# Similarity three rows behind the turns, GpSimd's splits reordered, and the last product of weights ahead of the graph's spread

## The edit

TensorE turns the first four rows, and then row m + 4 right after the similarity of row m. The reads of the ladder in `guess` become tensor_scalar with an accumulated output. GpSimd splits the products of W_lang ahead of the graph's low parts, once the last kept rows are summed. ScalarE makes the high parts of W_V ahead of the search, all four high parts of x ahead of the last row's search, and copies each product one step earlier. `product(2, 0)` is finished behind the degrees, and `product(2, 3)`, with its high and low parts, comes ahead of the spread, in another bank.

```diff
-        AHEAD, LAG = 2, 2
+        AHEAD, LAG = 2, 3
-        M_BANK = [bank[7], bank[3], bank[4], bank[0]]
+        M_BANK = [bank[7], bank[3], bank[4], bank[7]]
...
-            for n in range(NB + LAG):
-                if n < NB:
-                    turn_x(n // G, n % G)
-                if n >= LAG:
-                    similarity(n - LAG)
+            for n in range(G):
+                turn_x(0, n)
+            similarity(0)
+            similarity(1)
+            turn_x(1, 0)
+            similarity(2)
+            turn_x(1, 1)
+            turn_x(1, 2)
+            for n in range(LAG, NB):
+                similarity(n)
+                if n + LAG + 1 < NB:
+                    turn_x((n + LAG + 1) // G, (n + LAG + 1) % G)
...
+                if n == 2 * T + 3:
+
+                    eng.wait_ge(prod_used, 2 * T + 1)
...
+            count_found()
             product(2, 0, triangle=False, some=range(2))
-            count_found()
-            product(2, 0, triangle=False, some=range(2, T))
 
             eng.wait_ge(prod_used, 2 * T)
             eng.wait_ge(adj_made, 2)
             xw(0, 0)
             degrees()
+            product(2, 0, triangle=False, some=range(2, T))
             xw(0, 1)
             product(2, 1, triangle=False, some=range(2))
             spread_degrees()
             product(2, 1, triangle=False, some=range(2, T))
             product(2, 2, triangle=False)
+            product(2, 3, triangle=False)
...
             for b in ROWS:
                 mix(2, 0, b)
-            product(2, 3, triangle=False)
-            eng.wait_ge(prod_used, 2 * T + 3)
+            eng.wait_ge(prod_used, 3 * T)
             turn_h(0, 0)
...
             split_hi(NGA - 1, 3)
+            split_w_hi(2, range(T))
...
             count_signs(0, bound_of(0, STEPS), STEPS)
-            split_w_hi(2, range(T))
             split_w_hi(3, range(T))
...
-            x_split(0, 0)
-            x_split(0, 1)
+            for b in ROWS:
+                x_split(0, b)
             deviation(3)
+            copy_product(GRAV, 0)
             count_signs(3, bound_of(3, 0), 0)
-            x_split(0, 2)
+            copy_product(GRAV, 1)
             count_signs(3, bound_of(3, 1), 1)
-            copy_product(GRAV, 0)
+            copy_product(GRAV, 2)
             count_signs(3, bound_of(3, 2), 2)
-            copy_product(GRAV, 1)
+            copy_product(GRAV, 3)
             count_signs(3, bound_of(3, 3), 3)
-            copy_product(GRAV, 2)
+            copy_product(LANG, 0)
             count_signs(3, bound_of(3, 4), 4)
-            copy_product(GRAV, 3)
+            copy_product(LANG, 1)
             count_signs(3, bound_of(3, STEPS), STEPS)
-            x_split(0, 3)
-            for d in range(T):
-                copy_product(LANG, d)
+            copy_product(LANG, 2)
+            copy_product(LANG, 3)
...
-                linked(t, eng.tensor_tensor(step_of[:, t, :], ladder[:, 0:steps],
-                                            row_dev[:, t:t + 1].to_broadcast([P, steps]), ALU.mult))
+                linked(t, eng.tensor_scalar(step_of[:, t, :], ladder[:, 0:steps], row_dev[:, t:t + 1], None, ALU.mult,
+                                            ALU.add, accum_out=unused[:, 0:1]))
                 ready(t)
-                ins = eng.tensor_tensor(near[:, t, :], step_of[:, t, NEAR:NEAR + 2],
-                                        row_mv[:, t, 0:1].to_broadcast([P, 2]), ALU.add)
+                ins = eng.tensor_scalar(near[:, t, :], step_of[:, t, NEAR:NEAR + 2], row_mv[:, t, 0:1], None, ALU.add,
+                                        ALU.add, accum_out=unused[:, 1:2])
...
             ready("sum")
+            eng.sem_inc(rows_kept, 1)
...
             for d in range(T):
                 split_product(GRAV, d)
+
+            eng.wait_ge(rows_kept, 1)
+            for d in range(T):
+                split_product(LANG, d)
             for t in range(0, T, 2):
                 eng.wait_ge(anhi_done, t + 1)
...
-            for d in range(T):
-                split_product(LANG, d)
```

More of the change, by code:

```diff
@@ L199, in gnn_kernel @@
         step_of = sb("step_of", [P, T, 2 * STEPS + 3], F32)
+        unused = sb("unused", [P, 2], F32)
         near = sb("near", [P, T, 2], F32)
@@ L241, in gnn_kernel @@
         front_free = sem("front_free")
+        rows_kept = sem("rows_kept")
         prod_used = sem("prod_used")
@@ L845, in _ @@
                 mix(1, 1, b)
-            eng.wait_ge(prod_used, 3 * T)
             yt(GRAV, 0, 2)
@@ L1150, in output @@
                     normalised(o_two[g][:, b, :], g, 3, b).then_inc(o_act, 1)
-            x_split(0, 0)
-            x_split(0, 1)
+            for b in ROWS:
+                x_split(0, b)
             deviation(3)
+            copy_product(GRAV, 0)
             count_signs(3, bound_of(3, 0), 0)
-            x_split(0, 2)
+            copy_product(GRAV, 1)
             count_signs(3, bound_of(3, 1), 1)
-            copy_product(GRAV, 0)
+            copy_product(GRAV, 2)
             count_signs(3, bound_of(3, 2), 2)
-            copy_product(GRAV, 1)
+            copy_product(GRAV, 3)
             count_signs(3, bound_of(3, 3), 3)
-            copy_product(GRAV, 2)
+            copy_product(LANG, 0)
             count_signs(3, bound_of(3, 4), 4)
-            copy_product(GRAV, 3)
+            copy_product(LANG, 1)
             count_signs(3, bound_of(3, STEPS), STEPS)
-            x_split(0, 3)
-            for d in range(T):
-                copy_product(LANG, d)
+            copy_product(LANG, 2)
+            copy_product(LANG, 3)
             eng.wait_ge(dg_link, 1)
             eng.activation(dcol[:, 1, :], dcol[:, 0, :], ACT.Sqrt).then_inc(dg_sqrt, 1)
+            xw_split(0, 0)
             product_hi(0)
-            xw_split(0, 0)
             eng.preload_act_table_set("natural_log_exp_and_others")
@@ L1186, in _ @@
             product_hi(2)
+            product_hi(3)
             xw_split(0, 2)
@@ L1227, in _ @@
             ht_split(0, 3)
-            product_hi(3)
             for b in ROWS:
@@ L1639, in _ @@
             assert k[0] == DG_LINKS
+            xw_rest(0, 0)
             m_rest(0)
-            xw_rest(0, 0)
             eng.wait_ge(dg_link, DG_LINKS)
@@ L1664, in _ @@
             m_rest(2)
+            m_rest(3)
             chain = [0]
@@ L1940, in _ @@
             ht_rest(0, 3)
-            m_rest(3)
             add_up(1, 1, 2)
```

## The computation

```python
# layer A: a graph learned from all of x (64 x 128 x 512), every core needs it whole
x_norm = xn / jnp.maximum(jnp.linalg.norm(xn, axis=-1, keepdims=True), 1e-12)
mean_sim = jnp.einsum('nbl,mbl->nm', x_norm, x_norm) / B          # 512 x 512
# keep the k = 153 largest of each row but its own entry -> A
deg = A.sum(axis=0); dinv = rsqrt(deg)
An = dinv[:, None] * A * dinv[None, :]
out = jnp.einsum('sd,sbl->dbl', An, jnp.einsum('nbl,lo->nbo', xn, adj)) + bias
# then, for the core's 8 of the 64: layernorm(x + A(x)), two layers with adj @ x,
# and an attention-like layer with W_grav, W_lang and the product of W_V and W_O,
# each followed by layernorm(x + layer(x))
```

## Baseline

| what | before |
|---|---|
| times, us | 335.68, 334.97, 353.24 (median 335.68) |
| the profiled execution's own time, us | 335.26 |
| its span, us (slowest core) | 333.5 |
| TensorE matmul busy | 274.5 us (82%) |
| VectorE busy | 250.6 us (75%) |
| ScalarE busy | 163.2 us (49%) |
| GpSimd busy | 153.6 us (46%) |
| TensorE, a turn and a similarity, start to start at 119.57 to 121.04 us | 1.47 us |
| chain that ended last, by engine | DVE 41%, PE 39%, ACT 12%, issue 5% |

### One profiled run, no edit

The page is one execution under the profiler, slowest core; times in us unless marked ns, Lnnn a source line. Parts: engine busy times, 40 slices in busy tenths (PEclk is TensorE's granted clock), DMA queues, the critical chain, the costliest instruction groups (busy, mean ns, idle before and its releaser), DMA issues.

```text
span 333.5 us, 5675 instructions; the slowest of 8 cores (330.3 to 333.5 us)
## 1 busy us (share of the span) xinstructions
PE 274.5 (82%) x2076; PEld 178.3 (53%) x2076; DVE 250.6 (75%) x582; ACT 163.2 (49%) x332; POOL 153.6 (46%) x204
## 2 busy tenths in 40 slices
PE   0369888888878899999969979797588997989980
PEld 0236656666655677999736545332333664556430
DVE  0885888877888864398986848899888947767984
ACT  2563654556664565594273735332553245331353
POOL 2444556666656579417718299551231023010431
PEclk9996999999999999999979999989699999999996
DMA  6966334443334330401600000000000000000024
GB/s 157 335 208 251 130 126 144 176 188 126 128 126 131 122 126 2 129 3 29 227 0 0 3 0 3 0 0 0 3 0 1 2 2 0 0 2 0 2 95 157
DMA packets 7580, 26.13 MB, mean 78 GB/s; under 512 B 896, under 2 KB 1024, under 8 KB 5632
## 3 DMA queue, kind: packets, MB, share of 16 engines
q1 hardware_dynamic: 7552, 25.76, 23.4%
HBM read 23.66 MB, written 2.10 MB: 77 GB/s over the span
## 4 chain that ended last, share of the span: by engine, by line
DVE 41%; PE 39%; ACT 12%; issue 5%; DMA 2%; POOL 1%; DVEq 0%; ACTq 0%
DVE ss L1287 11%; PE bank L511 6%; PE bank L490 6%; PE bank L491 5%; PE bank L492 5%; DVE arena L1316 5%; ACT t_sb L906 4%; PE bank L516 3%; PE bank L513 3%; PE bank L503 3%; DVE arena L1768 3%; DVE stats L1703 3%; PE bank L514 2%; DMA h_sb<-x_turned 2%; DVE t_sb L1684 1%
## 5 line engine op out<-in xcount | busy, mean ns | idle before, releaser
L511 PE MATMUL bank<-arena 128*128 128x512 f16 (+3 forms) x256 | 71.7, 306 | 16.1 <-DVE arena L1316 16.1
L917 ACT ACTIVATE arena<-bank 128x512 f16<-128x512 f32 x64 | 38.0, 593 | 46.4 <-PE bank L503 46.4
L516 PE MATMUL bank<-arena 128*128 128x384 f16 (+1 forms) x192 | 53.6, 279 | 0.0
L513 PE MATMUL bank<-arena 128*128 128x384 f16 (+1 forms) x192 | 53.5, 279 | 0.0
L503 PE MATMUL bank<-ident,y_f 128*128 128x128 f32 x256 | 41.0, 287 | 13.5 <-POOL y_f L2049 13.5
L514 PE MATMUL bank<-arena 128*128 128x128 f16 x256 | 50.2, 222 | 0.0
L1287 DVE TENSOR_REDUCE ss<-t_sb 128x8 f32<-128x1024 f32 x32 | 38.9, 1215 | 14.9 <-ACT t_sb L906 14.9
L1316 DVE TENSOR_TENSOR arena<-bank,arena 128x512 f16<-128x512 f32 x64 | 42.5, 681 | 7.2 <-ACT arena L917 7.2
L503 PEld LDWEIGHTS bank<-ident,y_f 128*128 128x128 f32 x256 | 31.9, 149 | 14.3 <-issue 12.3
L511 PEld LDWEIGHTS bank<-arena 128*128 128x128 f16 x256 | 25.3, 99 | 21.3 <-ACT arena L917 16.7
L490 PE MATMUL bank<-arena 128*128 128x512 f16 (+1 forms) x100 | 31.9, 335 | 5.1 <-DVE t_sb L1679 2.0
(11 more groups left out here) (283 smaller groups left out, 672.3 us busy)
## 6 DMA issues: line engine op xcount, KB each, us to landing
o_sb<-x_turned SPq DMA_DIRECT2D x3, 1024.0 KB, 8.0
t<-x_turned SPq DMA_DIRECT2D x3, 1024.0 KB, 6.0
wg_both<-x_turned SPq DMA_DIRECT2D x3, 1024.0 KB, 6.0
wl_both<-x_turned SPq DMA_DIRECT2D x3, 1024.0 KB, 5.9
h_sb<-x_turned SPq DMA_DIRECT2D x3, 1024.0 KB, 5.9
arena<-x_own SPq DMA_DIRECT2D x2, 1024.0 KB, 8.5
h_sb<-x_turned SPq DMA_DIRECT2D x2, 512.0 KB, 7.1
o_sb<-L_gnn_W_grav SPq DMA_DIRECT2D x1, 1024.0 KB, 6.3
```

The source lines that it names most:

```text
L511: last = eng.matmul(S_BANK[t][:, r], hi[:, c], hi[:, r], start=first, stop=False)
L513: eng.matmul(S_BANK[t][:, off], hi[:, c], lo[:, off], start=False, stop=False)
L516: last = eng.matmul(S_BANK[t][:, off], lo[:, c], hi[:, off], start=False, stop=False)
L917: eng.activation(xn_part(q, HI, b), XT_BANK[n % len(XT_BANK)][:, :], ACT.Copy).then_inc(xnhi_done, 1)
```

## Timing with the edit

Faster: a run takes 4.6% less time than it did.

| what | before | after |
|---|---|---|
| median, us | 335.82 | 320.29 (319.24 to 320.36) |
| ratio, with its 95% interval | | 0.9538 (0.9508 to 0.9569) |
| span of the slowest core, us | 333.5 | 318.6 |
| chain that ended last, by engine | DVE 41%, PE 39% | PE 52%, DVE 32% |
| group steps on the chain: VectorE's sum of squares | 11% | 5% |

The run of 353.24 us of the kernel before fell in the chip's slower state and is in no ratio.

What follows compares the result with a forecast made beforehand. The prediction took a loop through VectorE, TensorE and ScalarE to bound the stream, then root and square at 6.2 us a period. From 335.7 us, 12 in the stream and 2 behind it gave 321.7; predicted 321.5 us, 316.5 to 327.5.

Steps and rivals of the forecast that it cites:

- The mechanism of the gain: Stream over 16 row groups: a loop through VectorE, TensorE and ScalarE sets the 7.20 us period; turns one row further ahead cut it to 5.4.
- what binds after it: Stream: root and square bind next, 4.75 us from sum to clamp plus about 1.3, so 6.05 us, taken as 6.2.
- Twelve periods at 1.0 us give 12 us: Stream: the period falls from 7.20 to 6.2 us, over twelve periods, a gain of 12 us.
- I count 2 us in all: Behind the stream: degrees some 3 us sooner, mostly lost before the spread, shorter wait, late correction off the chain; net gain 2 us.
- most of the 3 us is lost: Between degrees and spread: products of 1.3 and 2.6 us now stand there and take most of the degrees' 3 us lead.
- to shrink by about half a us from 2.03: TensorE's wait behind the first spread: of its 2.03 us about half a us goes.
- The way to the other side: Short vector steps land behind GpSimd's, period stays near 7.1 us, 2.6 us product uncovered: 337 us; within 2% had 0.07.

## Looking back

### Why the prediction was right

The forecast was 321.5 us, in a range of 316.5 to 327.5 and faster by over 2%; the kernel took 320.29 us for 335.82, ratio 0.9538 (0.9508 to 0.9569). The mechanism of the gain was named rightly, though not what binds after it. Two of the terms were off in size, in opposite directions (16.0 us for 12, and nothing for 2), so it is partly luck that the time came within 1.2 us.

**The main cause is the order of turns and similarities in the stream, and it was named.** Before the change, four rows took 7.20 us, though TensorE and VectorE each had only about 5.9 us of work. TensorE turned a row only behind a similarity that had waited for VectorE, ScalarE split the turned row (copied its high part), and the root and the next squares stood behind that split in ScalarE's order, so VectorE's next sum waited for them. With the turns one row further ahead the period is 5.88 us in nine of twelve periods, TensorE's own work. With that order alone the kernel took 320.55 us for 334.97 (0.9559); with everything else of the change and the old order it took 335.69 (1.0016, 0.9976 to 1.0057).

**That the waits went through ScalarE's order is shown with the turns left where they were.** With the root and one square moved ahead of a split the period fell to 6.68 us and the time to 328.4. With the second square moved too, VectorE waited for ScalarE 0.5 us in 70, but its short steps of 16 elements stretched beside GpSimd and held the period at about 6.8 us (328.9 us). With GpSimd's steps cut in two besides, TensorE was busy without a break from 40 to 80 us and the kernel took 318.3 us. So the larger distance isn't needed for it; what it does is to take out both rings (the loop just described, and a shorter one of the same kind through the second square), at a phase in which the short steps mostly miss GpSimd's. That only one ring was seen in the forecast cost nothing there, since the new turns loosen both.

**The step "Twelve periods at 1.0 us give 12 us" was mis-sized: 16.0 us.** The forecast took 6.2 us for the new period. It held that the steps from a sum of squares through the clamp (the lower bound on it) to the root and the next square would bind next: 4.75 us as read from the kernel before, 1.3 us of root, square and hand-overs, and a margin for GpSimd. But those 4.75 us (4.83 to the end of the clamp's row) held a clamp of 0.60 us that was itself stretched by GpSimd; in the changed kernel it takes 0.16 us in most periods, and TensorE's 5.88 us binds. The twelve periods between the first and the last root of the steady stream took 72.5 us for 87.0, 14.4 us less, and another 2.0 us were won ahead of them, where nothing had been counted.

**The step "I count 2 us in all" for what follows the stream was mis-sized: net, it is nothing.** The lead over the kernel before was 16.0 us at the end of the stream and 14.9 us at the end of the span. The pieces up to the degrees came nearly as forecast: the step on the ladder of thresholds that took 1.07 us takes 0.21, the count of the found entries no longer waits for a product, and the degrees come 3.1 us sooner over the stream's gain. Two losses had no term or too small a one. First, the 1.3 us and 2.6 us of products moved in front of the spread of the graph take nearly all of the 4.2 us of lead that go between the degrees and the spread, where the forecast said that most of the 3 us is lost; and TensorE's wait behind the first spread, which was to shrink by about half a us from 2.03, is 2.62 us, because a second low part of a product now stands ahead of the first sum on VectorE (two of them take 1.28 us, where one took 0.68). With the last product put back behind the second layer's mixes the kernel took 316.7 us (0.9451), some 2.9 us less than with it in front and 3.8 us less than the new turns alone, so this one part of the change costs what the others win. Second, with the count ahead of the product TensorE waits 2.07 us for it, where it had not waited, and behind that wait its granted clock fell to half speed on four of eight cores, the slowest among them. What that costs in the kernel's time was not tested by itself.

**The way to the other side** that the forecast named was that short vector steps land behind GpSimd's steps of 1.04 us and keep the period near 7.1 us. It is real: such steps go with the period of 6.54 us from 84 us on in the changed kernel, and with the 6.8 us throughout with the old turns and both squares moved. In the changed kernel it struck three of the twelve periods and by 0.7 us, so it cost 2 us and not the 12 that would have undone the gain.

### What to carry to other kernels

When every engine of a pipeline idles a little in each period, follow one item around: an in-order engine that copies item n out before it starts item n + 1's first step closes a ring, and the period is the ring's length and no engine's work. In this kernel either more distance or another order on that engine opened it; look for the next ring at once, for the longest hides it. Before filling a busy stretch with work that has stood in a later wait, check that the later wait isn't free: here 2.6 us of product moved onto the path, out of a place where TensorE waits 3.96 us even with the product there and 6.55 us without it. And when a step is moved ahead of the work that filled the wait in front of it, look at the wait that opens.

### What the runs showed of the hardware

- VectorE's steps of 16 elements took 0.17 us alone and up to 1.02 us beside GpSimd's of 1.04 us, whose end they share. With GpSimd's steps at 0.62 us the mean was 0.18 to 0.19, nearly the undisturbed time. That they slip in between two of GpSimd's steps would explain why nearly all of the excess went and not half; this is a reading, not shown. The Trainium skill, SBUF — State Buffer, "Who interferes with whom", says that a VectorE instruction in a 2-port mode and a GpSimd instruction, or a VectorE instruction with two SBUF inputs and a GpSimd instruction that reads SBUF, exclude each other for a whole instruction, and that whoever issues first holds the port. The trace agrees: VectorE's multiplication of two inputs begun at 90.05 us, inside a step of GpSimd that ends at 90.73, ends at 90.76, and the clamp begun at 88.36 ends at 89.27 beside GpSimd's end at 89.23.
- The same read of the ladder took 0.85 us as tensor_tensor and 0.23 us as tensor_scalar with an accumulated output, each while GpSimd was in a run of four steps (4.5 us). The same section of the Trainium skill exempts the form of tensor_scalar that writes out its accumulator from the modes that use the shared port; the trace agrees. The two reads together won 1.5 us on the search's chain. With all the other parts of the change, but without the new turns, nothing of it was left at the end (ratio 1.0016).
- TensorE's granted clock fell to half speed (1.2 of 2.4 GHz) behind waits of 2.03, 2.07 and 2.62 us, mostly on some cores and not on others with the same wait. In the changed kernel it fell on four of eight cores behind the wait of 2.07 us for the count, and on three of eight behind the later one of 2.62 us; there a matmul of 512 columns took 0.63 us for 0.38. With the last product late it fell on five of eight behind the first, and on one of eight behind the second, which was then 2.03 us. With the old turns and the rest of the change it fell on four of eight behind the count's wait, and behind the wait of 2.62 us on all eight (0.72 to 0.83 from 200 to 206 us). In the kernel before the wait for the count did not exist, and behind the one of 2.03 us all eight cores kept 1.00. So the length of the wait alone does not tell which core loses its clock.
- Not tried: GpSimd's halved steps together with the new turns, or alone with the rings left as they were; and the count put back behind half of the product, with the last product late.
